# k turned by transposing DMAs, and each head's attention two groups later

## The diff under test

The transposes of k on TensorE and their bank pTR are gone. ScalarE, after it has evicted the second and the fourth group of a head's k, waits for its own eviction and issues a transposing DMA of 128 x 1024 from k_dim to k_td; VectorE then waits for this DMA and multiplies by the decay in place, in SBUF. In the table, k turned moves from two and four groups after the start of the head to five and seven, and the rest of the attention moves two groups later. The weight pieces are placed anew; their number stays 64.

```diff
--- before.py
+++ after.py
@@ -94,14 +94,14 @@
     place = []
     for h in range(NH):
         if h == 0:
-            at = dict(k=(13, 27), kv=(15, 16, 28, 29), sc=(16, 17, 25, 29), o=(23, 24, 30, 31),
-                      ss=(25, 26, 32, 33))
+            at = dict(k=(16, 29), kv=(18, 19, 30, 31), sc=(19, 20, 25, 29), o=(23, 24, 32, 33),
+                      ss=(25, 26, 34, 35))
         elif h % 4 == 0:
-            at = dict(k=(2, 4), kv=(10, 14, 18, 22), sc=(23, 24, 25, 26), o=(25, 26, 27, 28),
+            at = dict(k=(5, 7), kv=(10, 14, 18, 22), sc=(23, 24, 25, 26), o=(25, 26, 27, 28),
                       ss=(27, 28, 29, 30))
         else:
-            at = dict(k=(2, 4), kv=(5, 6, 7, 8), sc=(7, 8, 9, 10), o=(9, 10, 11, 12),
-                      ss=(11, 12, 13, 14))
+            at = dict(k=(5, 7), kv=(7, 8, 9, 10), sc=(9, 10, 11, 12), o=(11, 12, 13, 14),
+                      ss=(13, 14, 15, 16))
         for rank, kind in enumerate(("k", "kv", "o", "sc", "ss")):
             for c, s in enumerate(at[kind]):
                 place.append((BASE[h] + s, rank, h, c, kind))
@@ -110,13 +110,13 @@
     pieces = []
     for h in range(1, NH):
         if h == 1:
-            starts = (1, 4)
+            starts = (2, 5)
         elif h % 4 == 0:
-            starts = (-4, -1, 2, 5, 8, 11, 14, 17)
+            starts = (-2, 1, 4, 7, 10, 13, 16, 19)
         elif h in (2, 6, 9, 11, 14):
-            starts = (-4, -1, 2, 5)
+            starts = (-3, 0, 3, 5)
         else:
-            starts = (-4, -1, 2)
+            starts = (-2, 1, 4)
         pieces += [BASE[h] + s for s in starts]
     for u, G in enumerate(pieces):
         order[G].append(("wt", u, 0))
@@ -154,7 +154,6 @@
         return es.enter_context(nc.psum_tensor(name, [128, 512], F32))
 
     pP = [ps(f"pP{i}") for i in range(3)]
-    pTR = es.enter_context(nc.psum_tensor("pTR", [128, 1024], BF16))
     pKV = ps("pKV")
     pSC = ps("pSC")
     pO = ps("pO")
@@ -244,13 +243,13 @@
     d_w = [sem(f"d_w{i}") for i in range(NW)]
     d_wf = [sem(f"d_wf{i}") for i in range(NW)]
     d_pn = [sem(f"d_pn{i}") for i in range(2)]
+    d_kt = [sem(f"d_kt{i}") for i in range(2)]
     d_wst = [sem(f"d_wst{i}") for i in range(2)]
     d_xT = [sem(f"d_xT{i}") for i in range(2)]
     d_out = [sem(f"d_out{i}") for i in range(4)]
 
     pe_x = sem("pe_x")
     pe_proj = sem("pe_proj")
-    pe_tr = sem("pe_tr")
     pe_kv = sem("pe_kv")
     pe_sc = sem("pe_sc")
     pe_o = sem("pe_o")
@@ -325,15 +324,6 @@
                     i = e.transpose(pX[half][:, s * 128:(s + 1) * 128],
                                     xntok[tt % 2][:, fc * 128:(fc + 1) * 128], id_bf[:])
                 i.then_inc(pe_x, 1)
-
-        def head_transposes(h, half):
-            e.wait_ge(a_proj, INDEX["k", h, 2 * half + 1] + 1)
-            if 2 * h + half > 0:
-                e.wait_ge(v_tr, 2 * h + half)
-            for s in range(8):
-                c = (half * 8 + s) * 128
-                i = e.transpose(pTR[:, s * 128:(s + 1) * 128], k_dim[:, c:c + 128], id_bf[:])
-            i.then_inc(pe_tr, 1)
 
         def attention(kind, h, c):
             vt = h * T
@@ -415,8 +405,6 @@
             for kind, a, b in order[G]:
                 if kind == "x":
                     x_transposes(a)
-                elif kind == "k":
-                    head_transposes(a, b)
                 elif kind in ("kv", "sc", "o", "ss"):
                     attention(kind, a, b)
                 elif kind == "rb":
@@ -458,8 +446,10 @@
         def attention(kind, h, c):
             n = 4 * h + c
             if kind == "k":
-                e.wait_ge(pe_tr, 2 * h + c + 1)
-                e.tensor_scalar_mul(out=k_td[:, c * 1024:(c + 1) * 1024], in0=pTR[:],
+
+                e.wait_ge(d_kt[c], 16 * (h + 1))
+                half = k_td[:, c * 1024:(c + 1) * 1024]
+                e.tensor_scalar_mul(out=half, in0=half,
                                     scalar1=kdec[:, h:h + 1]).then_inc(v_tr, 1)
             elif kind == "kv":
                 e.wait_ge(pe_kv, n + 1)
@@ -672,8 +662,19 @@
             if group in ("k", "q"):
                 e.wait_ge(pe_proj, G + 1)
                 dst = k_dim if group == "k" else q_dim
+                if group == "k" and ga > 0 and gb % 2 == 0:
+
+                    e.wait_ge(d_kt[gb // 2], 16 * ga)
                 e.activation(out=dst[:, gb * 512:(gb + 1) * 512], in_=pP[G % 3][:],
                              func=AF.Silu).then_inc(a_proj, 1)
+                if group == "k" and gb % 2 == 1:
+                    half = gb // 2
+                    if ga > 0:
+                        e.wait_ge(pe_kv, 4 * (ga - 1) + 2 * half + 2)
+                    e.wait_ge(a_proj, G + 1)
+                    e.dma_start_transpose(
+                        out=k_td[:, half * 1024:(half + 1) * 1024].rearrange("p (j d) -> p j d", d=128),
+                        in_=k_dim[:, half * 1024:(half + 1) * 1024]).then_inc(d_kt[half], 16)
             elif group == "v":
                 e.wait_ge(pe_proj, G + 1)
                 dst = O_sb[:, ga * T:(ga + 4) * T].rearrange("p (h t) -> p h t", t=T)
```

## The computation

```python
xn = layernorm(x)                                   # x: (8, 2048, 2048); core c works on x[c]
# lightning attention, 16 heads of 128; batch of two 4096-token sequences in the reference, blocks of 256
qkv = silu(einsum('bnf,of->bno', xn, w_qkv)); q, k, v = split per head
def step(kv, blk):                                  # over the blocks of a sequence
    o_inter = einsum('bhmd,bhde->bhme', qi * q_decay, kv)
    qk      = einsum('bhmd,bhnd->bhmn', qi, ki) * diag_decay
    o_intra = einsum('bhmn,bhne->bhme', qk, vi)
    kv_new  = block_decay * kv + einsum('bhmd,bhme->bhde', ki * k_decay, vi)
    return kv_new, o_inter + o_intra
out = norm_w * out * rsqrt(mean(out * out) + 1e-6)
s = einsum('bno,fo->bnf', sigmoid(xn @ w_gate.T) * out, w_out)
# 4-bit-plane FFN
weight = einsum('oin,n->oi', sigmoid(pweight) - sigmoid(nweight), exps * sigmoid(mask)) * scale
g = silu(xn @ weight.T + bias)
return x + s * g
```

## Where the time went without the edit

| what | value |
|---|---|
| time, median | 1479.32 us |
| the profiled execution: its time, its span | 1478.26 us, 1476.5 us |
| TensorE (PE) busy | 1435.1 us, 97% of the span |
| VectorE (DVE), ScalarE (ACT) busy | 735.0 us (50%), 507.1 us (34%) |
| TensorE's granted clock, mean of each core | 0.999 to 1.0 |
| share of the chain of waits that ended last | PE 92%, DVE 3%, DMA 2% |
| ScalarE's idle time before the tanh of the weight pieces, waiting for their load | 107.5 us |

### Its profile

The page is one execution under the profiler, slowest core; times in us unless marked ns, Lnnn a source line. Parts: engine busy times, 40 slices in busy tenths (PEclk is TensorE's granted clock), DMA queues, the critical chain, the costliest instruction groups (busy, mean ns, idle before and its releaser), DMA issues.

```text
span 1476.5 us, 21506 instructions; the slowest of 8 cores (1471.9 to 1476.5 us)
## 1 busy us (share of the span) xinstructions
PE 1435.1 (97%) x7736; PEld 695.6 (47%) x7736; DVE 735.0 (50%) x1244; ACT 507.1 (34%) x590; POOL 134.1 (9%) x372
## 2 busy tenths in 40 slices
PE   2999999999999999999999999999999999999998
PEld 1555544544454454455544444545444444444443
DVE  4673567655556664457665455565322322322324
ACT  4433344454434444345445444542211011011010
POOL 4551000001000000100000010000000000000000
PEclk9999999999999999999999999999999999999999
DMA  9921777576867757867678587562143343343341
GB/s 220 280 95 26 122 119 132 107 133 117 136 112 125 140 97 128 145 122 131 108 127 146 112 140 129 101 136 90 29 140 101 103 139 102 104 138 102 106 123 57
DMA packets 46471, 177.90 MB, mean 120 GB/s; under 512 B 5280, under 2 KB 13472, under 8 KB 34080
## 3 DMA queue, kind: packets, MB, share of 16 engines
q0 software_dynamic: 20736, 109.06, 44.0%
q1 hardware_dynamic: 25632, 67.47, 13.8%
HBM read 260.40 MB, written 25.17 MB: 193 GB/s over the span
## 4 chain that ended last, share of the span: by engine, by line
PE 92%; DVE 3%; DMA 2%; issue 1%; POOL 1%; SPq 0%; DVEq 0%; ACT 0%; POOLq 0%; ACTq 0%
PE pP L411 72%; PE pP L407 14%; DMA xtile<-x 2%; DVE kv_f L476 1%; PE pTR L335 1%; PE pSS L376 1%; PE pO L370 1%; PE pSC L354 1%; PE pKV L346 1%; PE pO L368 1%; DVE sT L489 1%; DVE pnr L508 0%; DVE wacc L443 0%; PE pO L325 0%; PE pSS L325 0%
## 5 line engine op out<-in xcount | busy, mean ns | idle before, releaser
L411 PE MATMUL pP<-xnT,wsl 128*128 128x512 bf16 x4096 | 915.2, 379 | 0.0
L411 PEld LDWEIGHTS pP<-xnT,wsl 128*128 128x128 bf16 x4096 | 396.3, 98 | 452.8 <-issue 0.6
L718 ACT ACTIVATE pnr<-pnr 128x2048 bf16<-128x2048 bf16 x128 | 243.9, 1906 | 107.5 <-DMA pnr<-pn 107.5
L411 PE MATMUL pP<-O_sb,wsl 128*128 128x512 bf16 x1024 | 223.5, 379 | 0.0
L602 DVE TENSOR_TENSOR s<-pP,rsq_rep 128x512 f32<-128x512 f32 x64 | 44.2, 691 | 270.2 <-PE pP L411 270.2
L697 ACT ACTIVATE g_t<-pP,biasW 128x512 bf16<-128x512 f32 x64 | 44.0, 688 | 366.0 <-PE pP L411 366.0
L407 PE MATMUL pP<-wsl,xnT 128*128 128x512 bf16 x768 | 168.2, 379 | 0.0
L411 PEld LDWEIGHTS pP<-O_sb,wsl 128*128 128x128 bf16 x1024 | 100.2, 98 | 120.8
L407 PEld LDWEIGHTS pP<-wsl,xnT 128*128 128x128 bf16 x768 | 74.6, 98 | 87.8
L476 DVE SCALAR_TENSOR_TENSOR kv_f<-kv_f,bd,pKV 128x128 f32<-128x128 f32 x224 | 77.6, 347 | 76.2 <-PE pKV L346 57.1
L508 DVE TENSOR_TENSOR pnr<-pnr 128x2048 bf16<-128x2048 bf16 x64 | 78.1, 1220 | 46.5 <-ACT pnr L718 46.5
(11 more groups left out here) (91 smaller groups left out, 891.3 us busy)
## 6 DMA issues: line engine op xcount, KB each, us to landing
pnr<-pn POOLq DMA_DIRECT2D x64, 1024.0 KB, 10.2
wsl<-wproj POOLq DMA_DIRECT2D x48, 512.0 KB, 11.7
xtile<-x SPq DMA_DIRECT2D x16, 1024.0 KB, 16.1
xT_fc<-xT SPq DMA_DIRECT2D x16, 1024.0 KB, 6.5
outT<-outb SPq DMA_DIRECT2D x64, 256.0 KB, 2.5
wffn_scr<-wst SPq DMA_DIRECT2D x64, 128.0 KB, 2.2
wsl<-wffn_scr SPq DMA_DIRECT2D x16, 512.0 KB, 7.0
wsl<-wout POOLq DMA_DIRECT2D x16, 512.0 KB, 5.2
```

Source lines behind the costliest of these rows:

```text
L411: i = e.matmul(pP[G % 3][:], wsl[w % NW][:, c * 128:(c + 1) * 128], rhs[:, c * T + b * 512:c * T + (b + 1) * 512], start=(c == 0), stop=(c ...
L718: e.activation(out=half, in_=half, func=AF.Tanh, scale=0.5).then_inc(a_pn, 1)
```

## A guess before measuring

TensorE, busy for 97% of the span, was taken to bound the kernel. The sum was -22.2 + 3.6 = -18.6 us, with a few us given back for collisions: 1463 us, range 1453 to 1512 us.

## Timing with the edit

Slower: a run takes 11.6% more time than it did.

The changed kernel took 1653.66 us (median) against 1478.65 us: 1.116 times as long, 95% interval 1.112 to 1.120. The profiled execution took 1660.19 us.

The account below looks back on a forecast made before the run.

Parts of the forecast that it names:

- hidden behind some 14 us of projections: Transposing DMA, issued after a head's second k group, needed by VectorE after the sixth: estimated 3 to 10 us, so hidden.
- a few us: Term of the sum for loads of pieces colliding with transposes: a few us of the gain given back.
- the idle half of VectorE and ScalarE: Both engines are idle half the time or more, so neither was expected to set the end by itself.
- The way to the other side that was named: Slow transposes delay piece loads, ScalarE evicts late, TensorE waits for banks: about 1556 us; slower by over 2%, chance 0.24.
- the gain it gave: TensorE's whole saving: -22.2 us for transposes leaving, plus 3.6 us of new waiting, makes -18.6 us.
- The DMA share that it took as 60 to 80% while heads run: DMA engines 60 to 80% busy during heads, given with the case that slow transposes delay the loads of weight pieces.
- The wait behind the last head: After the last sum of squares, some 7.0 us cover VectorE's and ScalarE's 10.6 us: TensorE waits about 3.6 us once.
- the 19.5 us of transposes that left TensorE's list: TensorE loses the 256 transposes of k: 19.5 us busy and 2.7 us of waiting ahead of them.

## Review

### Why the prediction was wrong

**Main cause.** A head's k is turned in two halves, a transpose each. The second is issued, in most heads, just behind the load of a slab (512 KB of projection weights), and a 1,024 KB piece load follows. In flight together, that transpose and what is issued behind it hold each other up: the transpose lands in up to 36 us, where 3.1 us is its time with nothing beside it, and the piece load in up to 36 us, where 10 is the median; the slab load ahead of it is not late (11.3 us). VectorE stands at the half of k that has not landed (211.8 us in all), the state updates behind it are late, and TensorE, which bounds the kernel, waits for them (126.8 us); ScalarE stands at late piece loads (246.9 us) and frees banks late. Holding the slab and piece loads until the transpose had landed brought the time from 1653.66 to 1511.19 us with every transpose still there. With only the first halves turned by DMA, which mostly meet no such loads, the kernel took 1492.23 us; with only the second halves, 1605.03 us in one run.

**The step that failed.** The prediction scaled a transpose's duration from that of a load four times as large and had it land in 3 to 10 us, hidden behind some 14 us of projections. Alone it is so: 3.1 us. The error was to take a duration from a median and apply it to a moment without asking what is in flight then; the term that the sum had for collisions of loads and transposes, "a few us", came to most of the 190.7 us between the forecast and the result (1653.66 - 1463). The order of issues was readable: the slab load goes out when the head's last k group is done, which is when the second half can be turned. It also took the idle half of VectorE and ScalarE as slack. VectorE works through its list in order, so one wait of up to 22.8 us for a half of k stopped the state updates that TensorE needed.

**It is the turning.** Two kernels copied the same 256 KB at the same place without turning them, one run each; in both, four of the eight cores had a lower clock (0.971 to 0.976) than the others (0.994 to 0.997), and only the others are compared. With a plain copy they took 1477.8 to 1482.4 us. With the copy cut into 256-byte runs, the packet size of the transposes, they took 1490.9 to 1499.2 us. The cores of the changed kernel took 1596.6 to 1658.5 us. So small packets explain a late copy, and some 14 us between the means of the two; about 100 us and more need the turning. The packets of the transposes also took longer themselves: 7.0% of the 16 engines' span (1658.5 us) against 2.6% (1526.7 us) for the cut copy's, and 4.0% (1510.0 us) with the loads held. What in the DMA engines makes a turning transfer and a load hold each other up was not tried.

The Trainium skill, page "Advanced Engine Details and Errata", section "X-Bar Transpose (TRN2)", says that transposing DMAs are as fast as regular ones. By themselves the two lie near each other here (3.1 us against 2.3 us for the plain copy); beside loads they do not (up to 36.1 against 13.2 us). The Trainium skill, page "DMA: Bandwidth & Descriptors", section "Rules for kernel authors", says, where it deals with corrupted data, that a transpose next to ordinary DMAs needs nothing. No run here speaks against that for the data; for the time these runs do.

**The way to the other side that was named** came close: transposes delay the piece loads, ScalarE evicts late, TensorE waits. It missed two things. It asked for transposes that are slow in themselves, and they are not. And it looked at ScalarE's banks alone (29.5 us of TensorE's waiting), while TensorE waited longest for state updates, behind VectorE standing at k (126.8 us). The two waits run side by side, and the chain of waits that ended last gives the transposes and the piece loads 11% of the span each, so what either would have cost without the other is not shown. At 3 us for each of 32 transposes, 96 us, less the gain it gave 1556 us, too little. The DMA share that it took as 60 to 80% while heads run has digits from 5 to 8 in most of these slices and 1 or 2 in three of them; nothing in the sum hung on it.

**The smaller terms.** The wait behind the last head was forecast as 3.6 us and measured 4.1. The new places were given nothing else and cost some 15 us in all (ratio 1.0099 with TensorE still turning k): moving the attention put state and scores where VectorE is late, for 9.0 us more of TensorE's waiting. Less the 19.5 us of transposes that left TensorE's list, that makes an estimated gain of about 5 us for a harmless transpose, not 18.6. Even this did not show: the plain copy, the nearest to a harmless transpose that was run, took 1477.8 to 1482.4 us on its four cores at the higher clock, where the cores of the kernel before took 1471.9 to 1476.5 us.

**The clock took a share as well.** Two stretches of head 2, before and while TensorE stood, in the windows view (length; busy time of TensorE, of its weight loads, of VectorE, ScalarE and GpSimd; granted clock, DMA share, which in this view can pass 1.00, GB/s):

```profile
219.00:233.00 14.00, 14.00 (x70) 6.46 (x69) 6.13 (x9) 4.83 (x5) 1.06 (x2) 1.00 1.13 101
...
242.00:264.00 22.00, 4.14 (x13) 1.66 (x14) 3.84 (x8) 5.17 (x5) 0.00 (x0) 0.50 0.60 79
```

With TensorE standing, the granted clock went from 1.00 to 0.50, from 2.4 to 1.2 GHz, and work resumed at the lower level. The two largest groups of projections that slowed took 17.4 and 6.4 us more than before (932.6 against 915.2, 174.6 against 168.2). The Trainium skill, page "TensorE: Matmul & The Clock Gate", Part 1, names the same two levels for a busy and an idle TensorE; these rows agree.

**What stays open.** With the loads held the kernel still took 1511.19 us. TensorE's waits for evictions (20.4 us) and the new places account for part of it; the rest was not taken apart. Nor was the order of the issues: in head 13 alone (counted from 0) the slab load went out 2.4 us behind the second transpose and the piece load 3.7 us behind it, and the transpose landed in 6.2 us, the piece load in 10.6 us. That points to the load just ahead of the transpose as a part of the cause, but no run tested it.

### To carry to other kernels

Before moving work from a saturated engine to a DMA, list what is issued within a few microseconds of the new transfer, and cost it as one of that company: here one transpose took 3.8 us and the next, issued 8 us later, 36.1 us. In this kernel a transposing DMA wanted a gap of its own between large loads; a wait that keeps the loads behind it recovered 142.5 of 175 us. And look at what stands behind the wait in the list of the engine that waits: a late operand in VectorE's list held up work that did not need it.

### What was not expected of the hardware

- A transposing DMA of 256 KB landed in 3.1 us with nothing beside it and in up to 36.1 us beside a slab load and a piece load; a 1,024 KB load issued behind it took 36.2 us and the small stores 32.2 us, against medians of 10.2 and 2.2 us before, while the slab load issued just ahead landed in 11.3 us. While this went on the DMA engines moved 93 GB/s on average over 37 us.
- The same bytes copied without turning, in packets of the same size, landed in 24.8 us at most, and ScalarE waited no longer for the piece loads than before (72.0 against 107.5 us).
